# A graph network's last stage: gathers placed ahead of the scatters, more units written directly, adds of 4 KB rows

### What is the reference?

```python
def sage_conv(x, src, dst, Wl, b, Wr, n_nodes):
    msg = x[src]
    ssum = segment_sum(msg, dst, num_segments=n_nodes)
    cnt = segment_sum(ones, dst, num_segments=n_nodes)[:, None]
    agg = where(cnt > 0, ssum / maximum(cnt, 1), 0.0)
    return agg @ Wl + b + x @ Wr

h = maximum(layernorm(x), 0.0)
x = x + attention_layer(h, Wq, Wk, Wv, edge_index)      # edge scores, exp, divided by their sum per row
h = maximum(layernorm(x), 0.0)
h1 = relu(sage_conv(h, src, dst, W1l, b1, W1r, n))      # 64 -> 128
x = x + sage_conv(h1, src, dst, W2l, b2, W2r, n)        # 128 -> 64
```

### What was edited?

Units are now halves of the 49 chunks of 2048 nodes (a chunk has 16 rows on each partition), so that two units in neighbouring slots form rows of 4 KB. `DIRECT` goes from 24 to 50, all other 48 units are kept in SBUF slots, and the units that were added out of the ring `xa` are gone. All 49 batches of rows of `agg_sums` are gathered in front of the first scatter (before: 30, the others between the scatters). Behind the last scatter there are 24 adds of 512 KB in place of 74 of 256 KB. `EDGE_FROM` stays at `DIRECT - 3` and so goes from 21 to 47.

```diff
-UNIT = P * R8
-UNITS = N // UNIT
-UTAIL = (N - UNITS * UNIT) // R8
-DIRECT = 24
-KEPT = ROUNDS
-LAST = UNITS + 1 - DIRECT - KEPT
+UNITS = 2 * (FULL + 1)
+DIRECT = 50
+KEPT = UNITS - DIRECT
 NX = 12
 X_AHEAD = 8
-AHEAD = 30
 
 EDGE_FROM = DIRECT - 3
...
         def unit_of(t, u):
-            if u == UNITS:
-                return t[UNITS * UNIT:N, :].rearrange("(p r) w -> p (r w)", r=R8)
-            return t[u * UNIT:(u + 1) * UNIT, :].rearrange("(p r) w -> p (r w)", r=R8)
+            chunk = chunk_of(t)[0][u // 2] if u // 2 < FULL else chunk_of(t)[1]
+            return chunk[:, u % 2 * R8 * D:(u % 2 + 1) * R8 * D]
...
             pool.wait_ge(scattered, 64 * OUT)
-            for b in range(AHEAD):
+            for b in range(ROUNDS):
                 for j in range(TILES):
                     gather_agg(b, j)
                 if b:
                     agg_batch_here(b - 1)
+            agg_batch_here(ROUNDS - 1)
             for n in range(NX):
                 pool.wait_ge(direct_out[n], 16 * len(range(n, DIRECT, NX)))
-            pool.wait_ge(s_out, 16 * (UNITS + 2 - DIRECT))
+            pool.wait_ge(s_out, 16 * (UNITS + 1 - DIRECT))
             for i in range(ROUNDS):
-                b = AHEAD + i // 2
-                if i % 2 and b - 1 < ROUNDS:
-                    agg_batch_here(b - 1)
                 scatter_out(i)
-                if b < ROUNDS:
-                    for j in (0, 1) if i % 2 == 0 else (2, 3):
-                        gather_agg(b, j)
-
-            out8 = out.rearrange("(n r) w -> n (r w)", r=R8)
-
-            def add(u, of, s):
-                pool.indirect_dma_start(out=out8, out_offset=bass.IndirectOffsetOnAxis(ap=unit_row[:, u:u + 1], axis=0),
+
+            out16 = out.rearrange("(n r) w -> n (r w)", r=ROWS)
+
+            def add(c, of, s):
+                pool.indirect_dma_start(out=out16, out_offset=bass.IndirectOffsetOnAxis(ap=chunk_row[:, c:c + 1], axis=0),
                                         in_=of, in_offset=None, compute_op=ALU.add).then_inc(s, 16)
 
             pool.wait_ge(s_mask, 6)
             pool.wait_ge(scattered, 64 * (OUT + ROUNDS))
-            for f in range(LAST):
-                s = DIRECT + KEPT + f
-                pool.wait_ge(y_read, s + 1)
-                after_waits()
-                add(s, xa[s % NX].rearrange("p r d -> p (r d)"), last_out[s % NX])
-                for t in range(2 * f, min(2 * f + 2, KEPT)):
-                    add(DIRECT + t, slots[:, t, :], kept_out)
+            for t in range(KEPT // 2):
+                if t == 0 or 2 * t + 2 > KEPT - 8:
+                    pool.wait_ge(y_read, DIRECT + max(2 * t + 2, KEPT - 8))
+                add(DIRECT // 2 + t, slots[:, 2 * t:2 * t + 2, :].rearrange("p t w -> p (t w)"), kept_out)
...
             def output(s):
                 dve.wait_ge(w2_done, node_group(s, 1) + 1)
                 own = xa[s % NX]
-                to = slots[:, s - DIRECT, :].rearrange("p (r d) -> p r d", d=D) if DIRECT <= s < DIRECT + KEPT else own
+                to = slots[:, s - DIRECT, :].rearrange("p (r d) -> p r d", d=D) if s >= DIRECT else own
                 V.tensor_tensor(to, own, Y[s % 2].rearrange("p (r d) -> p r d", d=D), ALU.add).then_inc(y_read, 1)
```

More of the change, by code:

```diff
@@ L43 @@
 R8 = 8
-UNIT = P * R8
-UNITS = N // UNIT
-UTAIL = (N - UNITS * UNIT) // R8
-DIRECT = 24
-KEPT = ROUNDS
-LAST = UNITS + 1 - DIRECT - KEPT
+UNITS = 2 * (FULL + 1)
+DIRECT = 50
+KEPT = UNITS - DIRECT
 NX = 12
 X_AHEAD = 8
-AHEAD = 30
 EDGE_FROM = DIRECT - 3
-assert UNITS * UNIT + UTAIL * R8 == N
+assert DIRECT % 2 == KEPT % 2 == 0 and KEPT <= ROUNDS
 def pieces(j):
@@ L119, in gnn_kernel @@
         lane = sb("lane", [P, 2])
-        unit_row = sb("unit_row", [P, UNITS + 1], i32)
+        chunk_row = sb("chunk_row", [P, FULL + 1], i32)
         cnt = sb("cnt", [P, ROUNDS, TILES])
@@ L256, in gnn_kernel @@
         kept_out = sem("kept_added")
-        last_out = [sem(f"last_added{n}") for n in range(NX)]
         def chunk_of(t):
@@ L263, in unit_of @@
         def unit_of(t, u):
-            if u == UNITS:
-                return t[UNITS * UNIT:N, :].rearrange("(p r) w -> p (r w)", r=R8)
-            return t[u * UNIT:(u + 1) * UNIT, :].rearrange("(p r) w -> p (r w)", r=R8)
+            chunk = chunk_of(t)[0][u // 2] if u // 2 < FULL else chunk_of(t)[1]
+            return chunk[:, u % 2 * R8 * D:(u % 2 + 1) * R8 * D]
         def unit_rows(tile, u):
-            return tile[0:UTAIL if u == UNITS else P]
+            return tile[0:P if u // 2 < FULL else TAIL]
         def bcast(col, inner):
@@ L295, in key_row_of @@
             return flat.rearrange("(a n) -> a n", a=1).broadcast_to([P, TILES * P])
-        ALL = DIRECT + KEPT + LAST
+        ALL = UNITS
         SAGE, OUT = ROUNDS, 2 * ROUNDS
@@ L346, in _ @@
                     load_lo_row(c - FIND_FROM + 1)
-                for u in range(begun, min(DIRECT + (UNITS + 1 - DIRECT) * (c + 1) // ROUNDS, UNITS + 1)):
+                for u in range(begun, DIRECT + (UNITS - DIRECT) * (c + 1) // ROUNDS):
                     sp.dma_start(unit_of(out, u), unit_rows(b2all, u)).then_inc(s_out, 16)
                     begun = u + 1
-            assert begun == UNITS + 1
+            assert begun == UNITS
             x_chunks, x_t = chunk_of(x)
@@ L385, in load_x1 @@
                         sp.wait_ge(direct_out[s % NX], 16 * (s // NX))
-                    elif s - NX < DIRECT + KEPT:
+                    else:
                         sp.wait_ge(y_read, s - NX + 1)
-                    else:
-                        sp.wait_ge(last_out[s % NX], 16 * ((s - NX - DIRECT - KEPT) // NX + 1))
                 sp.dma_start(unit_rows(xa[s % NX], s).rearrange("p r d -> p (r d)"), unit_of(x1_dram, s)).then_inc(x1_in[s % NX], 16)
@@ L403, in store_direct @@
                 sp.wait_ge(y_read, s + 1)
-                sp.dma_start(unit_of(out, s), xa[s % NX].rearrange("p r d -> p (r d)")).then_inc(direct_out[s % NX], 16)
+                sp.dma_start(unit_of(out, s), unit_rows(xa[s % NX], s).rearrange("p r d -> p (r d)")).then_inc(direct_out[s % NX], 16)
             for s in range(X_AHEAD):
@@ L423, in _ @@
                     load_x1(s + X_AHEAD)
[L424 to L427, removed]
+            sp.wait_ge(kept_out, 16 * KEPT // 2)
+            sp.wait_ge(s_out, 16 * (UNITS + 1 - DIRECT))
         @block.gpsimd
@@ L440, in _ @@
             G_.iota(lane_i[:], pattern=[[P, 2]], base=0, channel_multiplier=1).then_inc(s_mask, 1)
-            G_.iota(unit_row[:], pattern=[[P, UNITS + 1]], base=0, channel_multiplier=1).then_inc(s_mask, 1)
+            G_.iota(chunk_row[:], pattern=[[P, FULL + 1]], base=0, channel_multiplier=1).then_inc(s_mask, 1)
             pool.wait_ge(s_plain, 2)
@@ L807, in _ @@
             dve.wait_ge(s_z1, 16 * ROUNDS)
-            dve.wait_ge(s_out, 16 * (UNITS + 2 - DIRECT))
+            dve.wait_ge(s_out, 16 * (UNITS + 1 - DIRECT))
             node_cat(0)
```

### What did one profiled run look like?

One profiled execution on the slowest core, in us unless ns is written; L12 is line 12 of the kernel. 1 busy time (PEld: TensorE's weight loads), 2 busy tenths in 40 slices (PEclk: granted clock), 3 DMA queues, 4 the chain that ended last, 5 costly groups with the idle time before them and its releaser, 6 DMA issues. The chain is left out here.

```text
span 2395.3 us, 29186 instructions
## 1 busy us (share of the span) xinstructions
PE 1459.0 (61%) x8164; PEld 1137.2 (47%) x8164; DVE 1292.1 (54%) x5481; ACT 812.4 (34%) x2209; POOL 1863.8 (78%) x1462
## 2 busy tenths in 40 slices
PE   2466666666666653333333333379989889988783
PEld 1344444444444443232323232246767777777562
DVE  4365545655656636555555656447545444454662
ACT  2556552222222212222222222146434434344452
POOL 6778778777778776788888888777778877876787
PEclk9788777888888875555555555589989899999896
DMA  8944434544444536665656565456555455555799
GB/s 299 335 98 104 98 90 92 113 99 95 114 101 101 127 72 179 186 176 145 177 151 170 155 168 154 87 146 188 134 85 98 85 88 95 95 93 91 125 233 140
DMA packets 312680, 322.29 MB, mean 135 GB/s; under 512 B 210908, under 2 KB 215266, under 8 KB 312520
## 3 DMA queue, kind: packets, MB, share of 16 engines
q1 hardware_dynamic: 177560, 229.28, 29.1%
q0 software_dynamic: 120416, 65.25, 24.4%
q10 hardware_dynamic: 14544, 25.90, 3.6%
HBM read 175.46 MB, written 144.82 MB: 134 GB/s over the span
## 5 line engine op out<-in xcount | busy, mean ns | idle before, releaser
L957 PE MATMUL bank<-h_e,same 128*128 128x64 f32 x1960 | 350.7, 358 | 436.8 <-DVE same L620 434.6
L957 PEld LDWEIGHTS bank<-h_e,same 128*128 128x128 f32 x1960 | 338.8, 270 | 444.8 <-ACT h_e L912 442.4
L452 POOL DMA_INDIRECT got<-in_x,x_rows x352 | 342.7, 974 | 116.2 <-issue 100.9
L463 POOL DMA_INDIRECT out<-sums,dst_row x196 | 318.9, 1627 | 96.9 <-issue 96.3
L463 POOL DMA_INDIRECT agg_sums<-sums,dst_row x196 | 330.6, 1687 | 77.0 <-issue 59.8
L463 POOL DMA_INDIRECT att_sums<-sums,sum_row x196 | 313.8, 1601 | 69.4 <-issue 58.7
L1054 PE MATMUL bank<-catT,w 128*128 128x512 f32 x490 | 265.5, 625 | 58.8 <-ACT catT L931 58.8
L1067 PEld LDWEIGHTS bank<-w2r,gT 128*128 128x128 f32 x1568 | 213.5, 199 | 93.3 <-issue 81.9
L452 POOL DMA_INDIRECT got<-att_sums,src_key x196 | 200.8, 1025 | 62.1 <-issue 49.7
L452 POOL DMA_INDIRECT big<-agg_sums,src_key x196 | 196.5, 1003 | 65.0 <-issue 59.2
L657 DVE SCALAR_TENSOR_TENSOR area<-work,rstd 128x512 f32<-128x512 f32 x98 | 68.0, 694 | 318.9 <-issue 283.5
(11 more groups left out here) (133 smaller groups left out, 2700.3 us busy)
## 6 DMA issues: line engine op xcount, KB each, us to landing
att_sums<-work SPq DMA_DIRECT2D x49, 552.5 KB
area<-att_sums SPq DMA_DIRECT2D x48, 544.0 KB, 4.8
agg_sums<-work SPq DMA_DIRECT2D x49, 520.0 KB, 3.0
key_row<-key_dram ACTq DMA_DIRECT2D x98, 256.0 KB, 4.7
area<-x_dram SPq DMA_DIRECT2D x97, 256.0 KB, 4.4
area<-agg_sums SPq DMA_DIRECT2D x97, 256.0 KB, 4.6
area<-in_x SPq DMA_DIRECT2D x48, 512.0 KB, 3.6
x_dram<-area SPq DMA_DIRECT2D x48, 512.0 KB, 2.7
```

The source lines that it names most:

```text
L452: pool.indirect_dma_start(out=to, out_offset=None, in_=table, in_offset=bass.IndirectOffsetOnAxis(ap=row, axis=0)).then_inc(s, 16)
L463: pool.indirect_dma_start(out=table, out_offset=bass.IndirectOffsetOnAxis(ap=row_of(j), axis=0), in_=values[:, j, :], in_offset=None, comp ...
L957: ins = T.matmul(to[:, i * width:(i + 1) * width], same[b % 2][:, pieces(j) + i * P:pieces(j) + (i + 1) * P], values[:, j, :], start=(j == ...
```

### What were the times without the change?

| what | us |
|---|---|
| median of 3 runs | 2387.43 (2382.07 to 2392.35) |
| the profiled execution | 2397.01 |
| its span in the profile | 2395.3 |
| PE busy | 1459.0 (61%) |
| POOL busy | 1863.8 (78%) |
| DVE busy | 1292.1 (54%) |
| ACT busy | 812.4 (34%) |
| 196 scatters into `out`, first to last start | 1731.0 to 2244.0 |
| 74 unit adds, first to last start | 2248.2 to 2386.2 |

### What did the forecast say?

The prediction took the GpSimd chain of gathers, scatters and adds to set the last third's time. Its terms, 104 - 27 - 79 = -2 us, left the time at 2386 us, range 2364 to 2412 us.

### Did it help?

Slower: a run takes 1.5% more time than it did.

The changed kernel takes 2423.60 us (median of 6 runs, 2418.16 to 2430.77), the kernel before on the same chips 2389.83 us (6 runs, 2382.07 to 2392.35). The ratio is 1.0146, with a 95% interval of 1.0124 to 1.0167: slower by 1.5%, where no change was forecast.

The account below looks back on a forecast made before the run.

Parts of the forecast that it names:

- The adds: After the last scatter: 24 adds of twice the size take 68 us with the landing instead of 147, minus 79 us.
- The price in front: Before the first scatter: 76 more gathers and direct units up to the 50th move it from 1731 to about 1835, plus 104 us.
- 45 by issue: Adds at the end, strongest way to faster: held by issue alone, 45 us, giving 2369 us; faster by over 0.5%: chance 0.32.
- the rate of the old queue: Adds at the end, strongest way to slower: 7.26 MB per 56 us means 97 us, 2421 us; slower by over 0.5%: 0.32.
- The step that failed: Scatter loop: 49 rounds near 10.0 us without gathers take 490 instead of 517 us, minus 27.
- the last ten rounds of before: End of the old scatter loop: rounds without gathers take 9.9 us, against 10.7 for the first 39 with gathers between.

### Why was the prediction wrong?

**The main cause of the measured 1.5%.** Before, TensorE did its last 28 units after the last edge batch, beside the last scatters and the adds: 503 records, 18 units or 82 us of its work, fall into the 147 us of the adds alone. With 50 direct units, 26 of them run ahead of the first scatter instead, where nothing of the scatter chain can go on beside them, at 4.8 us each. Beside them GpSimd issues the 76 gathers that it had issued between the scatters. Together this makes the stretch from the first gather to the first scatter 102.8 us longer. The adds behind the last scatter give back 78.1 us, and the loop of 49 rounds of scatters in between, which should have paid the rest, gave nothing: 517.3 us became 525.9. The sum is 33.3 us, and the medians say 33.8.

**The price in front was right.** The prediction had +104 us, from 76 gathers at 1.34 us and 26 units at 4.8 us, and 102.8 came. Each of the two fills this time by itself. With the 76 gathers put back between the scatters and the direct units kept, GpSimd idled 104 us until the direct stores had landed, the stretch took 262.4 us in place of 263.4, and the time was 2430.1 us against 2423.6, with overlapping intervals of the ratios. With all gathers in front and 24 direct units, the stretch took 258.1 us and the kernel before 2475.7 us, 91 us more. So with the 26 units ahead of the first scatter the gathers beside them cost 1 us more, and it is the uncovered units that the change pays for.

**The adds were right.** The prediction had 68 us for them, between 45 by issue and 97 by the rate of the old queue; 68.9 came. The DMA engines hold them, but at about 210 GB/s, not at the rate of the 2 KB rows (about 140 GB/s, 256 KB in each 1.86 us of issue), since issue had set that one. With 2 KB rows put back, the part took 95.5 us and the kernel 2453.1 us.

**The step that failed was the loop.** The prediction took the last ten rounds of before, free of gathers, at 9.9 us as the measure of all rounds without gathers, and so counted 49 rounds at 10.0 us, minus 27 us. Measured were 10.76 us from the start of a round to the next, plus 8.6 us. Three things were wrong with it.

First, gathers in the loop were almost free. A round can't start before the last scatter of the round before has landed, and two gathers, 2.6 us with their gaps, went into that wait. With the gathers alone moved, the loop of the kernel before fell by 4.8 us, to 512.5 (10.48 us a round). Moving them out mostly made the wait visible: it averages 1.08 us ahead of a round before, and 3.51 us after, at a mean round of 10.57 and 10.76 us.

Second, the ten rounds were not like the others. In the first three the loads of key rows (the edges' keys, 256 KB a round) were still going on, and they took 10.0, 10.2 and 11.1 us; the last seven, without key rows, took 9.4 to 9.8 us. The loads of the units' rows went on. The last key row is the first line here, and then come loads of units only:

```profile
2172.90 0.33 SPq L400 DMA_DIRECT2D key_row<-key_dram  x1
2173.27 0.44 SPq L390 DMA_DIRECT2D area<-x_dram  x1
2173.76 0.52 SPq L395 DMA_DIRECT2D area<-agg_sums  x1
...
2188.26 0.53 SPq L395 DMA_DIRECT2D area<-agg_sums  x1
2188.83 0.66 SPq L390 DMA_DIRECT2D area<-x_dram  x1
...
2226.69 0.66 SPq L390 DMA_DIRECT2D area<-x_dram  x1
2230.40 0.52 SPq L395 DMA_DIRECT2D area<-agg_sums  x1
```

That loads are what makes a round longer was shown by cutting them: with all three loads beside the scatters cut to 8 partitions, the loop of the kernel after fell from 525.9 to 479.2 us and the kernel took 2375.5 us; with the key rows alone cut, 493.1 us and 2388.1 us.

Third, the new tiling brought slow loads into the loop. Four loads of 106 partitions, told in the last section, made four rounds about 10 us longer than the median; in the kernel before such a load came behind the scatters. So of the 35.6 us between the forecast for the loop (minus 27) and what was measured (plus 8.6), 22 are gain that the gathers didn't give (4.8 of 27) and about 10 are these loads. Some 3 us stay open, from single traces.

**TensorE was not what held the loop.** It shows 85% busy over the loop of the changed kernel, 93 and 90% in two windows of 100 us, at a granted clock of 0.90, 0.95 and 0.91, which invites that reading. With three scatters a round in place of four and the same TensorE work, rounds fell to 8.6 us, the loop to 421.2 us and the kernel to 2309.4 us, and the clock was 1.00 in the same windows (0.98 over the loop). TensorE has about 2 us of room in a round of the changed kernel. The Trainium skill, "Perfetto Trace Analysis", section "Identifying the Most-Contended Engine", warns that matmul busy time is a poor measure of how near TensorE is to its limit, and names instead the matmul throughput as a share of the peak and the weight loads' busy share. The traces fit this: 90 to 93% busy with matmuls still left room, and the weight loads' share was 74 to 77% in two windows of the changed kernel and 83 to 84% in the same windows once TensorE was the limit.

**What stays open.** With the gathers back in the loop and 50 direct units, the profiled loop took 546.9 us against 517.3 of the kernel before. The four rounds with loads of 106 partitions are 10.6 of these 29.6 us (52.5 us against 41.9 for the same rounds before); the rest was seen in one execution, at a mean granted clock of 0.86, and was not followed up. Nor was it followed up why the key rows, of the three loads, are the ones that hold up the scatters.

### What carries over to other kernels?

Before a group of DMA issues is moved off a serial chain, look at what the chain waits for at that place: issues that fill the wait for a landing cost next to nothing, and out of it they cost their full price. Work that another engine does beside the tail is covered by it; moved ahead of the chain it is bare, and the shorter tail must pay for it. If a rate is extrapolated from a few last repetitions, check that all the other traffic of the loop was still there in them.

### What did the runs show of the hardware?

**The wait from the end of the last scatter's issue to the next one that needs it** was never below 2.26 us, even with the loads cut, when the DMA engines were busy 27% of the time. About 0.7 us of it lie behind the landing: ScalarE's copy, which waits for the same scatters, starts that much ahead of GpSimd's next one in most rounds. The Trainium skill, "DMA: Bandwidth & Descriptors", section "Anatomy of one DMA — SWDGE (gpsimd) path", gives about 2.0 us as the fixed cost of a DMA, most of it the receipt of the write. The trace agrees with the size: of a wait of 2.4 us with the loads cut, 1.7 us are left up to the copy. No run here shows how much of that is the receipt.

**Loads of 106 partitions had a long tail on few DMA engines.** In the new tiling the last two units have 106 rows of partitions. Their four loads, of 212 KB, were issued at 2211.7, 2224.0, 2258.1 and 2270.9 us, and the rounds with those issues took 14.0, 12.7, 12.8 and 12.8 us against a median of 10.5. One other round, at 1916.4 us, was as long, 13.6 us; it had no such load and stays unexplained. The GpSimd timeline around the first two:

```profile
2212.66 1.55 POOL L453 DMA_INDIRECT out<-sums,dst_row  x1 [0.30 <-issue]
2220.42 1.55 POOL L453 DMA_INDIRECT out<-sums,dst_row  x1 [6.21 <-issue]
...
2226.02 1.55 POOL L453 DMA_INDIRECT out<-sums,dst_row  x1 [0.30 <-issue]
2233.14 1.55 POOL L453 DMA_INDIRECT out<-sums,dst_row  x1 [5.56 <-issue]
```

And the DMA view of 2213 to 2221 us in 40 slices (busy share in tenths; GB/s):

```profile
DMA  9991546769999995532122211111111111111000
GB/s 192 147 99 19 35 79 114 92 119 209 239 268 282 237 245 133 110 85 63 52 60 45 44 47 36 35 44 45 46 24 44 52 44 31 37 36 32 15 0 0
```

For the last 4 us before the next round starts, one to two tenths of the engines are busy, at 24 to 63 GB/s. The Trainium skill, the same page, section "Why a DMA increments its semaphore by 16 and not by 1", says that a copy uses the largest number of engines up to 16 that divides the slowest dimension of both its sides; for 106 partitions that is 2. The busy tenths agree with it. The four rounds cost about 10 us over the median (52.2 less 4 x 10.5), more than the whole 8.6 us by which the loop grew. They stood out at 12.3 to 13.2 us with only the key rows cut too, and were gone, 9.5 us each, when all loads there were cut to 8 partitions, these among them. In the kernel before, where the last unit had 84 partitions and was loaded behind the scatters, the same four rounds took 41.9 us. No run cut these four loads alone.
